# Cross-attention on two 64-row TensorE tiles, K/V and heads products behind the value block, and a re-staged last expert stage

### What does this kernel compute?

```python
q = (query @ Wq.T + bq).reshape(B, 100, 16, 8)       # 16 heads of 8
k = (ctx @ Wk.T + bk).reshape(B, 1444, 16, 8)
v = (ctx @ Wv.T + bv).reshape(B, 1444, 16, 8)
scores = jnp.einsum('bhqd,bhkd->bhqk', q, k) * scale
out = jnp.einsum('bhqk,bhkd->bhqd', softmax(scores), v).reshape(B, 100, 128) @ Wo.T + bo
...
topk_vals, topk_idx = jax.lax.top_k(flat @ router_w.T, 2)          # layer 3
h = gelu(jnp.einsum('td,ehd->eth', flat, fc1_w) + fc1_b[:, None, :])
y = jnp.einsum('eth,eoh->eto', h, fc2_w) + fc2_b[:, None, :]
out = jnp.einsum('te,eto->to', routing_w, y)
```

### Which lines change?

The 96 + 4 contraction rows of four heads become two blocks of 58 rows (16 high, 16 low, 2 for the maximum, 16 high), one at row 0 and one at row 64, with two heads each. Each score tile of 400 columns becomes two of 200 on different row blocks and PSUM banks; each maximum piece uses one block, alternately. R shrinks from 400 to 200 columns, the shift becomes two GpSimd operations, and a padded query weight is built once per layer. The K/V products, the projection and the heads products stand behind the value products of a block, ahead of its last maximum piece. The last expert stage is written anew: unrolled, with LayerNorm inside, weights split expert by expert, the gate applied once per expert to the output instead of to each chunk, the high part on ScalarE and the low part on VectorE. ScalarE's tables are loaded ahead in some stages.

```diff
+PR = 2 * HD
+HALF_ROWS = 64
+SHIFT_ROW = 2 * PR
+PART_ROWS = (0, PR, SHIFT_ROW + 2)
+USED_ROWS = PART_ROWS[2] + PR
...
+    PIECES = MC[::-1]
-    HEADS_SLOT = 5
+    HEADS_SLOT = 7
...
-        K_SLOTS = {NG - 1: {5: 0, 9: 1}, 0: {1: 2, 6: 3}}
+        K_SLOTS = {NG - 1: {5: 0, 9: 1}, 0: {1: 2, 5: 3}}
...
+        def half(p, at=0, n=USED_ROWS):
+
+            return slice(HALF_ROWS * p + at, HALF_ROWS * p + at + n)
...
-                h, c = k // len(MC), k % len(MC)
-                at = sum(MC[:c])
-                nc.tensor.matmul(pmax[0:S, k % 2, 0:MC[c]], R[0:KROWS, g, h, :], T[0:KROWS, par, g, at:at + MC[c]],
+                p, x, c = k % 2, k // 2 // len(PIECES), k // 2 % len(PIECES)
+                at = sum(PIECES[:c])
+                nc.tensor.matmul(pmax[0:S, p, 0:PIECES[c]], R[half(p), g, x, :], T[half(p), par, g, at:at + PIECES[c]],
                                  start=True, stop=True).then_inc(max_psum, 1)
...
-                    mm = nc.tensor.matmul(sc[0:n, 2 * (j % 2) + i, 0:GQ], T[0:SROWS, par, g, t * P:t * P + n],
-                                          R[0:SROWS, g, :, :].rearrange("p h s -> p (h s)"), start=True, stop=True)
+                    for p in range(2):
+                        mm = nc.tensor.matmul(sc[0:n, 2 * (j % 2) + p, i * 2 * S:(i + 1) * 2 * S],
+                                              T[half(p), par, g, t * P:t * P + n],
+                                              R[half(p), g, :, :].rearrange("p h s -> p (h s)"), start=True, stop=True)
...
                     elif k >= CH // 2 and is_step(s + 2):
-                        max_chunk(*ahead(2), k - CH // 2)
+                        max_chunk(*ahead(2), k - CH // 2, with_heads=s if k == HEADS_SLOT else None)
...
                 for j in range(0, PAIRS, 2):
                     score_pair(par, g, s, b, j, ahead)
                     row_max(2 * j)
-                    for k in range(2 * j, 2 * j + 4):
-                        extra(k)
                     score_pair(par, g, s, b, j + 1, ahead)
                     row_max(2 * j + 1)
                     row_max(2 * j + 2)
                     attend_pairs(*(ahead(-1) if j == 0 else (par, g, s, b)), AV_GROUPS[j + 1])
+                    for k in range(2 * j, 2 * j + 4):
+                        extra(k)
                     row_max(2 * j + 3)
...
+            def activate(N):
+                act.wait_ge(up_psum, N + 1)
...
+                act.activation(s[:, N % L, :], p_up[:, N % L, 0:GT], ACT.Gelu_apprx_tanh, bias=b1[:, n:n + 1])\
+                   .then_inc(act_ready, 1)
+
+            def high(N):
...
+                act.activation(h_hi[:, N % L, :], s[:, N % L, :], ACT.Copy).then_inc(hi_ready, 1)
...
+            def low(N):
...
+                dve.tensor_tensor(h_lo[:, N % L, :], s[:, N % L, :], h_hi[:, N % L, :], ALU.subtract)\
+                   .then_inc(lo_ready, 1)
...
+                dve.tensor_tensor(part[:], p_o[:, k % 2, 0:GT], g_sb[:, k % 2, :], ALU.mult).then_inc(gated, 1)
+                dve.wait_ge(gated, k + 1)
+                dve.tensor_tensor(accs, accs, part[:], ALU.add).then_inc(summed, 1)
```

More of the change, by code:

```diff
@@ L652, in stack @@
                 for g in range(NG):
-                    rows = slice(QUAD * g, QUAD * (g + 1))
-                    if g == NG - 1 and not first:
+                    if g >= NG - 2 and not first:
                         sp.wait_ge(stacked[g], STACK * b)
-                    for i, part in enumerate((khi, klo, khi)):
-                        sp.dma_start(T[QUAD * i:QUAD * (i + 1), par, g, :].bitcast(F32), part[rows, par, :].bitcast(F32))\
-                          .then_inc(stacked[g], 16)
+                    for p in range(2):
+                        rows = slice(QUAD * g + PR * p, QUAD * g + PR * (p + 1))
+                        for at, part in zip(PART_ROWS, (khi, klo, khi)):
+                            sp.dma_start(T[half(p, at, PR), par, g, :].bitcast(F32), part[rows, par, :].bitcast(F32))\
+                              .then_inc(stacked[g], 16)
+            sp.wait_ge(pads, 2)
+            for p in range(2):
+                for i, at in enumerate(PART_ROWS):
+                    rows = slice(QUAD * i + PR * p, QUAD * i + PR * (p + 1))
+                    sp.dma_start(bqr[half(p, at, PR), :], m.d[f"L{layer}_bq"][rows, :]).then_inc(moved, 16)
+                    sp.dma_start(m.mask[half(p, at, PR), :], m.d["mask"][rows, 2 * p:2 * p + 2]).then_inc(moved, 16)
+                rows = slice(KROWS + 2 * p, KROWS + 2 * p + 2)
+                sp.dma_start(m.mask[half(p, SHIFT_ROW, 2), :], m.d["mask"][rows, 2 * p:2 * p + 2]).then_inc(moved, 16)
             stack(0, 0, first=True)
@@ L664, in _ @@
                 for g in range(NG):
-                    sp.dma_start(T[KROWS:SROWS, par, g, :].bitcast(F32), m.ones[KROWS:SROWS, 0:C])\
-                      .then_inc(ones_loaded, 16)
+                    for p in range(2):
+                        sp.dma_start(T[half(p, SHIFT_ROW, 2), par, g, :].bitcast(F32), m.ones[0:2, 0:C])\
+                          .then_inc(ones_loaded, 16)
             with sp.Fori(0, B // 2 - 1) as it:
@@ L1071, in query @@
                 pool.wait_ge(q_sb, s + 1)
[L1072 to L1076, removed]
+                for p in range(2):
+                    low = half(p, SHIFT_ROW, PR + 2)
+                    pool.tensor_tensor(hl[low, :], qb[low, :], hl[low, :], ALU.subtract).then_inc(q_own, 1)
+                pool.wait_ge(q_own, 2 * s + 2)
+                pool.tensor_tensor(R[:, g, :, :], hl[:].unsqueeze(1).to_broadcast([P, 2, S]),
+                                   m.mask[:].unsqueeze(2).to_broadcast([P, 2, S]), ALU.mult)\
                     .then_inc(q_rows, 1)
@@ L1080, in shift @@
                 pool.wait_ge(shift_sb, s + 1)
-                pool.tensor_tensor(R[KROWS:SROWS, g, :, :], ms[KROWS:SROWS, :].unsqueeze(1).to_broadcast([HG, HG, S]),
-                                   m.mask[KROWS:SROWS, :].unsqueeze(2).to_broadcast([HG, HG, S]), ALU.mult)\
-                    .then_inc(shift_rows, 1)
+                for p in range(2):
+                    rows = half(p, SHIFT_ROW, 2)
+                    pool.tensor_tensor(R[rows, g, :, :], ms[rows, :].unsqueeze(1).to_broadcast([2, 2, S]),
+                                       m.mask[rows, :].unsqueeze(2).to_broadcast([2, 2, S]), ALU.mult)\
+                        .then_inc(shift_rows, 1)
             def context_low(par, b, c):
@@ L1088, in context_low @@
                     .then_inc(c_lo, 1)
+            pool.memset(bqr[:], 0.0).then_inc(pads, 1)
+            if layer == 1:
+                pool.memset(m.mask[:], 0.0).then_inc(pads, 1)
+            else:
+                pool.sem_inc(pads, 1)
+            pool.memset(WqR[:], 0.0).then_inc(wq_ready, 1)
+            pool.wait_ge(wq_ready, 1)
+            three = w["WqT"].rearrange("k g (i p r) -> k g i p r", i=3, p=2)
+            for i, at in enumerate(PART_ROWS):
+                pool.tensor_copy(WqR[:].rearrange("k g (p r) -> k g p r", p=2)[:, :, :, at:at + PR],
+                                 three[:, :, i, :, :]).then_inc(wq_ready, 1)
             for j in AV_HELD:
@@ L1759, in topk_moe_ffn @@
         b2 = a.sb("b2", [P, D])
-        work, val, oh1, oh2, gates = (a.sb(n, [S, B, E]) for n in ("work", "val", "oh1", "oh2", "gates"))
+        pick = a.sb("pick", [P, E, P], F32R)
+        shifted_by, work, val, oh1, oh2, gates, expo = (
+            a.sb(n, [S, B, E]) for n in ("shifted_by", "work", "val", "oh1", "oh2", "gates", "expo"))
         big = a.sb("big", [S, B])
         big2 = a.sb("big2", [S, B])
-        loaded, = a.sems("loaded")
-        wide = [S, B, E]
[L1766 to L1769, removed]
@@ L1788, in topk_moe_ffn @@
-        expert_ffn(nc, m, a, loaded, loads, wr, [w1], w2, HC, ACT.Gelu_apprx_tanh, b1, b2, route, val, work, gates)
+        xs = Split(a, "xs", [P, B, S], loaded=False)
+        ghl = a.sb("ghl", [S, B, P], F32R)
+        gT = a.sb("gT", [P, B, S], F32R)
+        s = a.sb("s", [P, L, GT])
+        pick_raw = s[:].rearrange("p l t -> p (l t)")[:, 0:E * P].rearrange("p (e q) -> p e q", e=E)
+        h_hi, h_lo = (a.sb(n, [P, L, GT], F32R) for n in ("h_hi", "h_lo"))
+        g_sb = a.sb("g_sb", [P, 2, GT])
@@ new lines, in topk_moe_ffn, with expert, group, _ @@
+        ln = LayerNorm(nc, m, a, p_up)
+        block = a.ctx.enter_context(nc.Block())
+        def expert(e):
+            return slice(HC * e, HC * (e + 1))
+        def group(i):
+            return slice(BG * i, BG * (i + 1))
+        @block.sync
+        def _(sp):
+            sp.dma_start(wr[:], m.d["L3_router_wT"]).then_inc(small_loaded, 16)
+            sp.dma_start(b1[:], m.d["L3_b1"]).then_inc(small_loaded, 16)
+            sp.dma_start(w1.raw, m.d["L3_fc1T"]).then_inc(w1_loaded, 16)
+            sp.dma_start(pick_raw, m.d[f"pick{E}"]).then_inc(late_loaded, 16)
+            sp.dma_start(b2[:], m.d["L3_b2"]).then_inc(late_loaded, 16)
```

(162 more changed lines are left out.)

185 lines of the change are left out of this document (139 added, 46 removed).

### What did one profiled run look like?

One profiled execution on the slowest core, in us unless ns is written; L12 is line 12 of the kernel. 1 busy time (PEld: TensorE's weight loads), 2 busy tenths in 40 slices (PEclk: granted clock), 3 DMA queues, 4 the chain that ended last, 5 costly groups with the idle time before them and its releaser, 6 DMA issues. The chain is left out here.

```text
span 2936.5 us, 64354 instructions
## 1 busy us (share of the span) xinstructions
PE 2567.5 (87%) x19818; PEld 1767.6 (60%) x19818; DVE 2185.2 (74%) x4452; ACT 1616.0 (55%) x3140; POOL 829.0 (28%) x980
## 2 busy tenths in 40 slices
PE   5966799999999656999999999786999999998798
PEld 3652466666666434666666666673666666665686
DVE  4449677777777776777777777675777777776898
ACT  2421466666666432666666666333666666665443
POOL 2000222222222102222222231351222222221576
PEclk9969799999999876999999999797999999999799
DMA  5600232233233001332232232112323323322000
GB/s 158 214 29 20 64 72 65 66 81 69 52 81 71 18 1 43 83 71 62 69 80 66 55 71 51 37 31 53 70 52 81 71 55 76 71 59 71 9 0 11
DMA packets 69754, 180.31 MB, mean 61 GB/s; under 512 B 14316, under 2 KB 41312, under 8 KB 69184
## 3 DMA queue, kind: packets, MB, share of 16 engines
q1 hardware_dynamic: 69668, 179.23, 24.7%
HBM read 71.34 MB, written 0.82 MB: 25 GB/s over the span
## 5 line engine op out<-in xcount | busy, mean ns | idle before, releaser
L895 DVE TENSOR_REDUCE attn_mx<-attn_pmax 100x1 f32<-100x484 f32 (+1 forms) x2304 | 1446.8, 655 | 329.4 <-PE attn_pmax L735 299.3
L1015 ACT ACTIVATE attn_pbuf<-attn_sc 128x800 f32<-128x800 f32 x1152 | 962.4, 838 | 331.3 <-PE attn_sc L760 312.7
L735 PE MATMUL attn_pmax<-attn_T,attn_R 96*100 96x484 f32 (+1 forms) x2304 | 900.0, 425 | 13.6 <-DVE attn_mx L895 6.9
L760 PE MATMUL attn_sc<-attn_R,attn_T 100*128 100x400 f32 (+1 forms) x2304 | 672.6, 374 | 0.3
L735 PEld LDWEIGHTS attn_pmax<-attn_T,attn_R 96*100 96x100 f32 x2304 | 369.9, 167 | 332.4 <-DVE attn_mx L895 282.3
L780 PE MATMUL attn_acc<-attn_pbuf,all_vaug 128*32 128x200 f32 x9288 | 517.6, 340 | 26.5 <-issue 25.0
L780 PEld LDWEIGHTS attn_acc<-attn_pbuf,all_vaug 128*32 128x32 f32 x9288 | 241.9, 109 | 256.6 <-issue 198.2
L760 PEld LDWEIGHTS attn_sc<-attn_R,attn_T 100*128 100x128 f32 (+1 forms) x2304 | 361.7, 185 | 19.7 <-issue 10.7
L1081 POOL TENSOR_TENSOR attn_R<-attn_ms,all_mask 4x400 fp32r<-4x400 f32 x192 | 163.5, 851 | 533.2 <-ACT attn_ms L1006 533.2
L1073 POOL TENSOR_TENSOR attn_hl<-attn_qb,attn_hl 32x100 fp32r<-32x100 f32 x192 | 76.0, 396 | 779.0 <-ACT attn_hl L1000 779.0
L1006 ACT ACTIVATE attn_ms<-attn_sc 4x100 f32<-4x100 f32 x192 | 47.3, 246 | 335.1 <-PE attn_sc L760 279.2
(11 more groups left out here) (285 smaller groups left out, 3208.9 us busy)
## 6 DMA issues: line engine op xcount, KB each, us to landing
attn_T<-attn_khi SPq DMA_DIRECT2D x384, 180.5 KB, 3.7
all_cT<-in_ctxT SPq DMA_DIRECT2D x64, 722.0 KB, 4.2
attn_T<-attn_klo SPq DMA_DIRECT2D x192, 180.5 KB, 3.9
bidaf_cN<-in_ctx SPq DMA_DIRECT2D x16, 704.0 KB
ffn_w<-in_L_fc1T SPq DMA_DIRECT2D x1, 2048.0 KB, 8.3
ffn_w<-in_L_fc2T SPq DMA_DIRECT2D x1, 2048.0 KB, 12.2
ffn_bias<-in_L_bias SPq DMA_DIRECT2D x1, 1024.0 KB
all_X<-in_x SPq DMA_DIRECT2D x1, 800.0 KB
```

What stands on the lines that cost most here:

```text
L735: nc.tensor.matmul(pmax[0:S, k % 2, 0:MC[c]], R[0:KROWS, g, h, :], T[0:KROWS, par, g, at:at + MC[c]], start=True, stop=True).then_inc(max_ ...
L760: mm = nc.tensor.matmul(sc[0:n, 2 * (j % 2) + i, 0:GQ], T[0:SROWS, par, g, t * P:t * P + n], R[0:SROWS, g, :, :].rearrange("p h s -> p (h ...
L895: dve.tensor_reduce(mx[:, sp, h, c:c + 1], pmax[0:S, k % 2, 0:MC[c]], AX.X, ALU.max)\
L1015: act.activation(pbuf[:, place(g, j), :, :], sc[:, 2 * (j % 2):2 * (j % 2) + 2, 0:GQ], ACT.Exp)\
```

### How long did it take before?

| what | value |
|---|---|
| three runs, median (lowest to highest) | 2937.76 us (2937.09 to 2948.58) |
| profiled execution, span | 2938.47 us, 2936.5 us |
| PE, PE weight load, DVE busy | 2567.5, 1767.6, 2185.2 us |
| ACT, POOL busy | 1616.0, 829.0 us |
| DMA, mean | 61 GB/s |

### What did the forecast say?

TensorE was taken to bound attention, with VectorE as the floor below it. From 2938 us, 210 us for attention and 30 us for the last expert stage were subtracted, giving 2698 us; predicted 2700 us, range 2600 to 2850.

### What happened to the run time?

The kernel now needs 34.8% more time.

| | before | after |
|---|---|---|
| median (lowest to highest) | 2938.99 us (2937.09 to 2948.58), 4 runs | 4011.13 us (3947.18 to 4068.04), 4 runs |
| ratio, 95% interval | | 1.3484 (1.3367 to 1.3601) |
| mean granted TensorE clock | 0.942 | 0.653 |
| span of the profiled execution | 2936.5 us | 4036.4 us |

The ratio uses the two faster of the four runs of the changed kernel, 3947 and 3984 us (clock 0.679 and 0.668), while its page and windows are of one of the two slower runs (4038.59 us, clock 0.653).

What follows compares the result with a forecast made beforehand.

Steps and rivals of the forecast that it cites:

- TensorE bounds attention: In each attention step of 10.8 us, TensorE is busy 10.3 us and is the bound; VectorE's 8.4 us is the floor.
- Two row tiles in parallel: In attention's score and maximum products, overlapping half-row tiles remove up to 2.2 of some 4.5 us streamed per step.
- The place of the K/V, projection and heads products: In attention, K products moved behind the value block hide their wait for VectorE's klo, 0.5 us per step.
- Changes of tile shape: In attention, new switches between tile shapes (query, shift, heads, K/V against scores) add an estimated 1 us per step.
- The sum of 1.1 us per step saved: Attention as a whole: 9.7 us expected per step, 1.1 us less, 210 us over 192 steps.
- VectorE's floor and the gaps of two buffers: In attention, VectorE's 8.4 us per step plus handoff gaps left by two maximum buffers count against the saving.
- The last expert stage saves 30 us: Top-k experts: chunks fall from 1.35 to about 1.25 us and split weights shorten the start, together 30 us.
- The strongest way to the other side: Rival, 0.15 slower: half-row weight loads in attention's scores do not overlap, 0.6 us per step slower, 3023 us.

### Why was the prediction wrong?

The main cause of the slowdown is TensorE's granted clock: it fell from a mean of 0.942 to 0.653, and it fell with the row tiles. With the row tiles kept and the K/V, projection and heads products put back in their old place, the kernel still took 3821 us at a clock of 0.686; with the new place alone it took 3111 us at an unchanged 0.944. Two properties of the row tiles each bring the clock down by themselves: their products work on 50 rows of the array instead of 96 and 100, and they stand among full-row products, so the array changes its shape more often, 17 times per attention step (one batch, four heads; 192 steps in all) instead of 8.5. With full-row products kept and only a 64-row product of 16 columns put ahead of each maximum, 20 more changes per step, the kernel took 5294 us at a clock of 0.554, with the same tiny product on 128 rows 3293 us at 0.893. With the products of scores and maxima cut to 65 rows, which is no 64-row tile, it took 3552 us at 0.738; with 72 rows 3038 us at 0.906. How the loss of this change divides between rows and shapes was not separated: no run has 50 rows without the changes of shape, and its score products run two at a time, on 100 rows together.

Point by point:

- **TensorE bounds attention at 10.3 of 10.8 us per step, with VectorE's 8.4 us below.** Right for the kernel before.
- **Two row tiles in parallel take up to 2.2 us per step off TensorE.** This step failed. The overlap is real: at full clock four products of 200 columns end within 0.47 us, against 0.53 us for two of 400. But the sum took the clock of before, 1.00 in the stretches it was read from, for granted. In the stretch from 600 to 1000 us the clock of the changed kernel was 0.58 and a step took 17.2 us. Nor did the saving come at full clock: with the row tiles and the old place a step took 11.0 us in two stretches at 1.00, against 10.8 us before. In a 28 us stretch of the changed kernel at full clock a step took 12.0 us. By that, 1.2 us x 192 = 230 us of the 1110 us lost ahead of the last stage are there at full clock, most of them the new place's (171 us alone), and the other 880 us are the clock's, an estimate, as the full-clock stretch is short.
- **The place of the K/V, projection and heads products saves 0.5 us per step by hiding the wait for klo, VectorE's low part of the keys.** Mis-signed. The wait (14.8 us in a stretch of 400 us, 0.4 us per step) went, but the new place alone cost 171 us (3110.5 against 2939.6 us) at an unchanged clock of 0.944. TensorE works in order, so all of the block's long work now stands between its third and fourth maximum: VectorE runs out of maxima meanwhile (idle ahead of them 69.4 instead of 51.9 us in 400), and TensorE then waits for the two maximum buffers (30.9 instead of 2.0 us).
- **Changes of tile shape cost 1 us per step.** About right as time at 1.2 GHz, but not the whole price. One change cost about 0.15 us at 1.2 GHz (20 more of them took 3.0 us per step), so the 8 new ones of this change make 1.2 us, an estimate. The forecast counted only that time and not the loss of clock that goes with it. The Trainium skill, "TensorEngine Tiling (Array Packing)", Key Properties, says that a change of tiling mode drains TensorE; the 0.65 us from a full-row product to a 64-row one, against 0.51 us to one that also uses the full array, agree.
- **The sum of 1.1 us per step saved.** The terms (2.2 and 0.5 off, 1.0 on) add up to 1.7; the rest was left for VectorE's floor and the gaps of two buffers without a figure for them.
- **The last expert stage saves 30 us.** Right: 38 us. A chunk went from 1.33 to 1.22 us (45 and 49 of them in 60 us); over 128 chunks that is 14 us, an estimate, and the other 24 us were not taken apart.
- **The strongest way to the other side was weight loads that do not overlap, 3023 us.** Wrong mechanism: at full clock the four half-row loads of a score pair ended within 0.30 us. Its sum was off as well: 1.9 and 1.0 on, 1.2 and 0.5 off are 1.2 us per step and 3138 us, not 0.6 and 3023. That route had 15% and no path through the clock.

A natural reading of the trace, that TensorE lost its clock because it waited more for VectorE, was also wrong. With rows 0 to 57 alone and no second tile, TensorE was busy 398.6 of 400 us and still at 0.50 throughout. The Trainium skill, "TensorE: Matmul & The Clock Gate", What's actually happening, says that the chip sets the clock by how busy TensorE has recently been. Busy time as the profile's records show it does not agree with that in this run. Why fewer rows and more changes of shape lower the clock stays open: the runs show only that they do.

The full-row filler shows that the clock is not the whole price. A product of 384 columns on all 128 rows ahead of each of the 12 maxima raised the mean clock from 0.653 to 0.709 in the profiled runs, but the time from 4011 to 4813 us, as it also brought those columns and some 18 more changes of shape per step.

### What carries over to other kernels?

Before replacing a full-row product by smaller row tiles, ask what the clock will do, not only how many columns are saved: contraction rows that seem wasted can be what keeps TensorE at 2.4 GHz, and a TensorE-bound kernel that loses it takes up to twice as long (20.6 instead of 10.8 us per step with 58 rows). Look at the granted clock of each stretch first; when products that nobody changed are longer, the clock is the cause. Do not gather an in-order engine's long work between two products that another engine is fed by, if only two buffers cover the gap.

### What did the runs show of the hardware that was not expected?

- TensorE busy 398.6 of 400 us at a clock of 0.50, with products on 58 rows. Rows in use and mean clock: 96 and 100 rows 0.942, 72 rows 0.906, 65 rows 0.738, 58 rows (a 64-row tile) 0.559; 50 rows on two such tiles side by side, the change itself, 0.653.
- One 64-row product of 16 columns ahead of each of 12 maxima per step: 0.554, against 0.893 for the same product on 128 rows. The control itself was 12% slower than before, of which part is also clock.
- At full clock 72 and 100 rows took the same time per step (606 and 603 VectorE operations in 400 us).
- At full clock two products of 200 columns on different 64-row blocks start 4 ns apart in the records, yet a step with them took 11.0 us against 10.8 us with full rows.
